# One batch of shared-expert work moved into the last steps of cross attention, its squares given to GpSimd, in a one-core fp32 decoder layer

**Trace summary.** How to read it: one execution, slowest core, us unless ns; L and a number is a source line. 1 busy time by engine, 2 the same in 40 slices (tenths; PEclk the granted TensorE clock), 3 DMA queues, 4 the chain that set the end, 5 groups by cost and what they waited for, 6 DMA issues and landing times.

```text
span 475.0 us, 10493 instructions
## 1 busy us (share of the span) xinstructions
PE 422.4 (89%) x3528; PEld 318.8 (67%) x3543; DVE 328.7 (69%) x933; ACT 221.9 (47%) x430; POOL 262.5 (55%) x382
## 2 busy tenths in 40 slices
PE   5866989999999999999999987979589999999950
PEld 5354556667676676667766566868547899999950
DVE  6755656775877767776864569998745567777764
ACT  1331655553556645554754526565156434444410
POOL 8700764766767647777572615545174775555440
PEclk9975989999999999999999999999779999999995
DMA  8432132222122221225002680000011132225106
GB/s 281 170 98 71 36 94 65 64 58 57 43 70 68 69 68 36 53 66 151 3 3 71 167 376 0 1 2 1 8 50 56 51 84 74 68 70 160 59 35 177
DMA packets 31233, 37.24 MB, mean 78 GB/s; under 512 B 5756, under 2 KB 22812, under 8 KB 30796
## 3 DMA queue, kind: packets, MB, share of 16 engines
q1 hardware_dynamic: 28764, 29.31, 22.2%
q0 software_dynamic: 2416, 7.25, 4.0%
HBM read 14.13 MB, written 9.56 MB: 50 GB/s over the span
## 4 chain that ended last, share of the span: by engine, by line
PE 69%; DVE 14%; SPq 6%; issue 4%; DMA 4%; ACT 2%; DVEq 0%; POOL 0%; POOLq 0%
PE ps L1274 10%; PE ps L1252 9%; PE ps L1289 8%; PE ps L1463 7%; PE ps L1473 6%; SPq L332 5%; PE ps L1229 3%; PE ps L1426 3%; PE ps L1417 3%; PE ps L1224 3%; PE ps L1216 3%; PE ps L1203 3%; DVE cstat L1029 2%; DVE cstat L1057 2%; PE ps L1178 1%
## 5 line engine op out<-in xcount | busy, mean ns | idle before, releaser
L621 ACT ACTIVATE probT<-ps 128x1024 f32<-128x1024 f32 (+3 forms) x128 | 88.2, 702 | 72.8 <-PE ps L1274 72.5
L497 POOL TENSOR_SCALAR_AFFINE_SELECT probT<-probT 128x256 f32<-128x256 f32 x128 | 52.2, 408 | 98.8 <-ACT probT L621 98.6
L788 DVE CUSTOM_DVE_ANT_0 ps<-ps,c_V 128x384 f32<-128x384 f32 (+1 forms) x128 | 78.0, 642 | 15.1 <-PE ps L1252 14.9
L1274 PE MATMUL ps<-big,lstack 98*128 98x512 f32 (+3 forms) x256 | 74.0, 380 | 3.8 <-DMA big<-mT 3.5
L1252 PE MATMUL ps<-lstack,big 96*128 96x128 f32 (+3 forms) x256 | 73.8, 387 | 4.0 <-ACT wB L563 2.1
L1274 PEld LDWEIGHTS ps<-big,lstack 98*128 98x128 f32 x256 | 42.1, 195 | 32.1 <-issue 28.4
L491 POOL TENSOR_TENSOR early<-probT 128x768 f32<-128x768 f32 x32 | 58.4, 1825 | 0.0
L537 POOL DMA_INDIRECT y_tokens<-ystage,y_row x39 | 38.1, 976 | 34.9 <-DVE ystage L1113 33.7
L1252 PEld LDWEIGHTS ps<-lstack,big 96*128 96x128 f32 x256 | 48.8, 209 | 4.6 <-DVE negm L788 1.1
L791 DVE TENSOR_REDUCE negm<-ps 128x2 f32<-128x512 f32 (+1 forms) x48 | 31.8, 687 | 27.7 <-PE ps L1255 17.8
L1289 PE MATMUL ps<-probT,latent 128*32 128x128 f32 (+3 forms) x512 | 48.3, 451 | 0.0
(11 more groups left out here) (199 smaller groups left out, 776.8 us busy)
## 6 DMA issues: line engine op xcount, KB each, us to landing
big<-qhi SPq DMA_DIRECT2D x128, 64.0 KB, 2.0
big<-qlo SPq DMA_DIRECT2D x64, 64.0 KB, 2.0
x_slots<-probT POOLq DMA_DIRECT2D x1, 2515.5 KB, 8.3
xg<-x_slots SPq DMA_DIRECT2D x39, 64.5 KB, 2.0
f_up<-in_wup SPq DMA_DIRECT2D x1, 2304.0 KB, 8.8
f_dn<-in_wdown SPq DMA_DIRECT2D x1, 2304.0 KB, 13.7
probT<-y_tokens SPq DMA_DIRECT2D x4, 512.0 KB, 5.1
value_scratch<-c_V SPq DMA_DIRECT2D x8, 154.0 KB
```

The costliest lines, as they stand in the source:

```text
L497: nc.gpsimd.affine_select(out=probT[:, n % PIECES, :, 0:P], in_=probT[:, n % PIECES, :, 0:P], compare_op=ALU.is_ge, fill=0.0, base=0, patt ...
L621: nc.scalar.activation(probT[:, n % PIECES, :, 0:w], ps[:, 2 + 2 * (n % 2):4 + 2 * (n % 2), 0:w], ACT.Exp).then_inc(s["probs_ready"], 1)
L788: nc.vector.tensor_tensor_reduce(sc, sc, mask_add[:, L - w:L], -1.0, -2.0 * NEG, ALU.add, ALU.min, neg_max[:, u % 2, heads[0], j:j + 1]).t ...
L1274: last = nc.tensor.matmul(ps[:, bank, 0:w], lstack[:, b * L + i * P:b * L + (i + 1) * P], qstack[b % 2][:, h, i * P:L], start=True, stop=True)
```

**Timings so far.**

| what | before |
|---|---|
| median of 3 runs | 475.68 us (475.42 to 476.79) |
| the profiled execution's own time | 476.85 us |
| its span in the profile | 475.0 us |
| mean granted TensorE clock | 0.951 |
| TensorE busy | 422.4 us (89%) |
| TensorE weight load busy | 318.8 us (67%) |
| VectorE busy | 328.7 us (69%) |
| ScalarE busy | 221.9 us (47%) |
| GpSimd busy | 262.5 us (55%) |
| chain that ended last, largest part | TensorE 69%, VectorE 14% |

**Computes.**

```python
def _L0_ffn_ref(x, W_router, W_up, W_down, W_sh_up, W_sh_down):
    B, T, D, H, E, TOPK = (2, 256, 128, 512, 8, 2)
    def sq_relu(x):
        return jnp.square(jax.nn.relu(x))
    x_flat = x.reshape(-1, Dd)
    logits = x_flat @ W_router
    probs = jax.nn.sigmoid(logits)
    topk_probs, topk_idx = jax.lax.top_k(probs, TOPK)
    topk_probs = topk_probs / (jnp.sum(topk_probs, axis=-1, keepdims=True) + 1e-06)
    combine = jnp.zeros((N, E), dtype=x.dtype).at[jnp.arange(N)[:, None], topk_idx].add(topk_probs)
    out = sq_relu(x_flat @ W_sh_up) @ W_sh_down
    for e in range(E):
        h = sq_relu(x_flat @ W_up[e])
        out = out + combine[:, e:e + 1] * (h @ W_down[e])
    return out.reshape(Bb, Tt, Dd)
x = x + _L0_attn_ref(_layernorm(x, axis=-1), ...)
x = x + _L0_xattn_ref(_layernorm(x, axis=-1), ctx_768, ...)
x = x + _L0_ffn_ref(_layernorm(x, axis=-1), ...)
```

**Patch.** The up product of shared batch 0 moves from behind the cross pipeline into its step NT + 2, and the down product of batch 0 into step NT + 5. The squares of batch 0 are made by GpSimd. The choice, the counts and the slots of the first half come one step earlier. Behind the pipeline the down product of a batch now stands directly behind the up product of the same batch. The shared expert uses other PSUM banks, its Relu buffer and the staging tiles lie in memory that an earlier stage has left, and the ring of staging tiles has sixteen in place of eight.

```diff
-        TRANSPOSE_BANK, LOGIT_BANK = (0, 0, 0, 1), (0, 2)
+        TRANSPOSE_BANK, LOGIT_BANK = (0, 0, 0, 5), (0, 6)
+        SHARED_UP_BANKS, SHARED_DOWN_BANK = (2, 3, 4), (1, 7)
-        YR = 8
+        YR = 16
-        ystage = sb_later("ystage", [P, YR, D])
+        ystage = early[:, 0:YR * D].rearrange("p (i d) -> p i d", i=YR)
-        shared_relu_buf = qhi[:, :, :].bitcast(F32)
+        shared_relu_buf = early[:, YR * D:YR * D + HC * L].rearrange("p (c n) -> p c n", c=HC)
...
(GpSimd, behind the cross normalisation)
+            for n in range(HC):
+                pool.wait_ge(s["shared_relu_ready"], n + 1)
+                nc.gpsimd.tensor_tensor(shared_h[0][:, n, :], shared_relu_buf[:, n, :], shared_relu_buf[:, n, :], ALU.mult
+                                        ).then_inc(s["shared_hidden_ready"], 1)
...
(ScalarE, cross pipeline and behind it)
+                if t == NT + 1:
+                    route_exp(0)
                 if t == NT + 2:
-                    route_exp(0)
+                    shared_relu(0)
             root(5)
-            shared_relu(0)
             route_evacuate(2)
             route_evacuate(3)
             route_exp(1)
-            shared(0)
             for b in range(1, B):
                 shared_relu(b)
                 shared(b)
...
(VectorE)
-                if t == NT + 3:
-                    route_choice(0)
...
+                if t == NT + 2:
+                    route_choice(0)
+                if t == NT + 3:
+                    route_slots_first()
                 if t == NT + 4:
-                    route_slots_first()
-                if t == NT + 5:
                     route_shares(0)
             dve.wait_ge(s["cross_out_free"], NT)
             route_stats(1)
             route_norm(1)
+            shared_add(0)
             route_choice(1)
             route_slots_second()
+            shared_add(1)
             route_shares(1)
+            shared_add(2)
...
(TensorE)
-                if t == NT + 4:
+                if t == NT + 3:
                     counts(0)
...
-                if t == NT + 2:
-                    route_logits(0)
...
+                if t == NT + 1:
+                    route_logits(0)
+                if t == NT + 2:
+                    pe.wait_ge(s["ffn_w_in"], 32)
+                    pe.wait_ge(s["cross_shifted"], NT)
+                    shared_up(0)
+                if t == NT + 5:
+                    shared_down(0)
-            pe.wait_ge(s["ffn_w_in"], 32)
             pe.wait_ge(s["cross_out_free"], NT)
             pe.wait_ge(s["slots_ready"], 1)
-            shared_up(0)
             route_transposes(2)
             route_transposes(3)
             route_logits(1)
             shared_up(1)
-            shared_down(0)
+            shared_down(1)
             counts(1)
-            for b in range(2, B):
-                shared_up(b)
-                shared_down(b - 1)
-            shared_down(B - 1)
+            shared_up(2)
+            shared_down(2)
+            shared_up(3)
+            shared_down(3)
             for n in range(ST + 3):
...
                 if n == 1:
                     pe.wait_ge(s["slots_ready"], 2)
+                    pe.wait_ge(s["shared_added"], 3)
```

More of the change, by code:

```diff
@@ L647, in route_evacuate, with shared, shared_relu @@
                 nc.scalar.activation(xnT[:, b * L:(b + 1) * L], ps[:, TRANSPOSE_BANK[b], :], ACT.Copy).then_inc(s["x3nT_free"], 1)
+            def shared(b):
+                for n in range(HC * b, HC * (b + 1)):
+                    act.wait_ge(s["shared_relu_ready"], n + 1)
+                    if b >= 2:
+                        act.wait_ge(s["shared_down_ready"], b - 1)
+                    nc.scalar.activation(shared_h[b % 2][:, n % HC, :], shared_relu_buf[:, n % 4, :], ACT.Square).then_inc(s["shared_hidden_ready"], 1)
+            def shared_relu(b):
+                for n in range(HC * b, HC * (b + 1)):
+                    act.wait_ge(s["shared_up_ready"], n + 1)
+                    if n >= HC:
+                        act.wait_ge(s["shared_hidden_ready"], n - HC + 1)
+                    nc.scalar.activation(shared_relu_buf[:, n % HC, :], ps[:, SHARED_UP_BANKS[n % 3], :], ACT.Relu
+                                         ).then_inc(s["shared_relu_ready"], 1)
             def route_exp(hf):
@@ L891, in _, with shared_add @@
             chain(nc.vector.tensor_scalar(xrow[:, :, D], tile_index[:, 0:NT], float(2 * P), below_sum[:, 0:1], ALU.mult, ALU.add))
+            def shared_add(b):
+                dve.wait_ge(s["shared_down_ready"], b + 1)
+                nc.vector.tensor_tensor(acc[:, b * TB:(b + 1) * TB, :], ps[:, SHARED_DOWN_BANK[b % 2], :].rearrange(
+                    "p (j n) -> p j n", j=TB), acc[:, b * TB:(b + 1) * TB, :], ALU.add).then_inc(s["shared_added"], 1)
             def route_stats(hf):
@@ L1088, in combine @@
                                                acc[:, t, :], ALU.mult, ALU.add).then_inc(s["combined"], 1)
-            shared_add(0)
-            shared_add(1)
             for n in range(ST + 3):
@@ L1100, in _ @@
                 if n == 1:
-                    shared_add(2)
                     shared_add(3)
@@ L1339, in route_logits, with shared_up, shared_down @@
                 last.then_inc(s["logits_ready"], 1)
+            def shared_up(b):
+                for n in range(HC * b, HC * (b + 1)):
+                    if n >= 3:
+                        pe.wait_ge(s["shared_relu_ready"], n - 2)
+                    nc.tensor.matmul(ps[:, SHARED_UP_BANKS[n % 3], :], f_up[:, NE - 1, (n % HC) * P:(n % HC + 1) * P],
+                                     xnT[:, b * L:(b + 1) * L], start=True, stop=True).then_inc(s["shared_up_ready"], 1)
+            def shared_down(b):
+                pe.wait_ge(s["shared_hidden_ready"], HC * (b + 1))
+                if b >= 2:
+                    pe.wait_ge(s["shared_added"], b - 1)
+                for j in range(TB):
+                    for c in range(HC):
+                        last = nc.tensor.matmul(ps[:, SHARED_DOWN_BANK[b % 2], j * P:(j + 1) * P], shared_h[b % 2][:, c, j * P:(j + 1) * P],
+                                                f_dn[:, NE - 1, c, :], start=c == 0, stop=c == HC - 1)
+                last.then_inc(s["shared_down_ready"], 1)
             def counts(hf):
```

**Outcome.** Slower: a run takes 2.8% more time than it did.

| what | before | after |
|---|---|---|
| median, measured together | 476.0 us (475.42 to 476.79) | 489.43 us (488.33 to 492.19) |
| time of the profiled execution | 476.85 us | 488.33 us |
| its span | 475.0 us | 486.5 us |
| TensorE busy | 422.4 us | 427.0 us |
| TensorE idle (span less busy) | 52.6 us | 59.5 us |

The kernel became slower: ratio 1.028, 95% interval 1.0256 to 1.0305. In the two profiled executions 11.5 us were added to the span, 6.9 us as idle time of TensorE and 4.6 us as busy time, although its work is the same. An execution can also fall in a slower state; of all those told of here only one did, that of 492.69 us with the squares moved to ScalarE, and the ratios leave it out.

What follows compares the result with a forecast made beforehand. TensorE was taken to bound the kernel behind the cross pipeline and in the slot loop. Losses of 1.0 us in the pipeline and 4.3 us for the order made 481.0 us; 3 us for the clock made 484.0, range 478.5 to 490.0 us.

Steps and rivals of the forecast that it cites:

- the end of the cross pipeline: Pipeline's last steps: at least 1.3 us gained by moved products, set against one more value product behind the routing; 1.0 us lost.
- the order: Behind the cross pipeline: 8.4 us of waits in batches 1 to 3, less 3.6 us given back; 4.8, say 4.3 us lost.
- the clock: Three new gaps may bring falls of TensorE's clock; about half of them do, at some 2 us each, 3 us more.
- That step: Batches 1, 2 and 3 each wait for their own last Relu, 0.60 us, and four squares, 2.18 us: some 2.8 us each.
- One down product fewer in that stretch: Behind the pipeline one down product less stands there, giving back 3.6 us of the 8.4 us of waits.
- small gaps: Behind the pipeline the new waits absorb existing small gaps, so the loss is 4.3 us instead of 4.8.
- the part inside the cross pipeline: Pipeline's last steps, with batch 0's moved products and the routing of half 0 one step earlier: 1.0 us lost.
- The term for the later value products: Pipeline's end: two value products instead of one wait behind half 0's routing; one costs 2.29 us at half clock.
- The gain: Behind the pipeline batch 0's down product, perhaps 4.5 us, replaces its up product of 5.76 us: at least 1.3 us won.
- The other side: ScalarE's work stays hidden, as if the 8.4 us of gaps did not exist: 472.6 us; chance of faster by over 0.3% 0.10.

**Why the time rose by 2.8%, and where the forecast fell short.**

The forecast was 484.0 us, 8 us slower than before, and 489.43 us was measured, 13.4 us slower. The direction and the main mechanism were right; a second mechanism was not seen, and some sizes were off. At the start of the slot loop, in the two profiled executions, the forecast's terms were 1.0 us for the end of the cross pipeline, 4.3 us for the order and 3 us for the clock, and 3.7, 5.0 and 3.1 us were measured.

**The main cause is TensorE's order behind the cross pipeline.** The down product of a batch now stands directly behind its own up product, so TensorE waits for the last Relu and four squares of ScalarE in each of three batches, where the down product of the batch before used to fill that time. With that order alone put back to the older pattern the kernel took 476.45 us, 13.0 us less than with the change. In the two traces 10.5 us of it lie between the up product of batch 1 and the slot loop (34.48 against 23.98 us); 1.1 us lie ahead of the first half's logits, where the two kernels are alike. The trace of the changed kernel has the waits as brackets on three rows, 2.76 us each, 8.3 us in all; the prediction had 2.8 us each from the lengths of one Relu (0.60 us) and four squares (2.18 us). That step held to 0.1 us in all. One down product fewer in that stretch, moved to the pipeline's end, gave 3.6 us back, as forecast. The further 0.5 us that the waits were to absorb of small gaps didn't come: without the clock's part the way from the up product of batch 1 to the slot loop grew by 5.0 us, not 4.3.

**The clock adds to it.** The prediction took one and a half falls of the clock at 2 us each, 3 us. The trace has two falls: two of the three down products took 5.47 and 5.32 us, the third 3.84 us, so that the falls cost 3.1 us together. That the sum came out is partly luck, as there were more falls and each cost less. With matmuls whose result nobody reads put into the three waits, so that TensorE hardly stood still, all three took 3.84 us and the kernel 485.96 us, 3.5 us less, although the clock now fell in the up product of batch 1 and cost 1.7 us there. So a wait of 2.76 us ahead of TensorE cost 3.8 us on average, and the waiting and the clock make 8.3 + 3.1 - 3.6 = 7.8 us, close to the 8.15 us by which the way from the up product of batch 1 to the slot loop grew in the profile (26.33 to 34.48 us).

**The step that failed is the part inside the cross pipeline.** It was put at 1.0 us lost and measured 3.7 us, read at the start of batch 1's up product (354.55 us before, 358.24 us after); 0.24 us of it was there before the first half's logits. The rest has three terms:

- The prediction reckoned only one more value product behind the routing, about 2.3 us, and didn't name the squares that go to GpSimd, so they had no price. They ran beside VectorE's choice of experts and stretched it from 4.07 to 6.63 us, which is on the path: counts, slots, the residual adds and the last value products all wait for it. With the squares on ScalarE the choice took 4.18 us. Of the 2.5 us between, 1.4 us reached the first product behind the pipeline. In the older order of TensorE the same step from GpSimd to ScalarE took the time from 476.45 to 474.37 us.
- The term for the later value products was nearly right. With the older order and without GpSimd's squares the first product behind the pipeline started 2.2 us later than before, counted from the first half's logits, against 2.3 us assumed.
- The gain was wrong. The prediction let the down product of batch 0 take 4.5 us where the up product had taken 5.76 us, hence 1.3 us won. It took 5.63 us, since the waits for VectorE ahead of it remained and with them the half clock: the granted clock was 0.50 from 348 to 352 us, and the value product in front of it took 2.47 us (2.29 us before, also at half clock). The gain was 0.1 us, and 0.2 us up to the up product of batch 1. Nor did the work moved earlier remove the wait: TensorE stood still for 3.4 us ahead of the counts, against 2.7 us before.

**The other side.** The strongest way to a faster kernel was said to be that ScalarE's work stays hidden behind TensorE, for 472.6 us. It did not stay hidden. With the older order and the squares on ScalarE the kernel took 474.37 us, 0.5% less than the 476.68 us of the kernel before (interval 0.3 to 0.8%); that this is near 472.6 us is partly chance, as the loss up to the up product of batch 1 was 1.9 us there, and not 1.0. What remained of the change was thus worth 2.3 us. The change lost that and 13 us more: 13.0 us to the order of the three other batches and 2.1 us to GpSimd.

**What stays open.** Neither the sixteen staging tiles nor the other banks and buffers were tried alone. The slot loop and the tail took 94.12 us before and 93.78 us after, so there is little for the tiles to explain. Of the 2.3 us gained with the older order and the squares on ScalarE, the trace has 1.3 us between the first half's logits and the slot loop, where the moved products are; the rest lies outside and has no shown cause. Nor was it tried to leave the choice at its old step; how much of the 2.2 us at the pipeline's end that would return isn't known. Why one of three equal waits was not followed by the half clock is open too, and so is why, in the kernels with the older order or the filled waits, the clock fell in the up product of batch 1 with only 0.74 us of idle time shortly ahead.

**What to carry to other kernels.**

Between a product and the one that needs its activation there has to be other work for TensorE, here 2.76 us of it for the last Relu and the four squares; when one batch is taken out of such an alternation, check what now fills the gap for those that remain. A short wait ahead of TensorE can cost more than its length: here 2.76 us cost 3.8 on average. Before work goes to an idle engine, look at what its neighbours do at that moment: GpSimd beside a chain of small two-input VectorE operations on the path made that chain 60% longer, while ScalarE took the same squares at no cost to the path that the trace shows.

**What the runs showed of the hardware.**

- Three waits of 2.76 us, each with 3.6 us or more of work at 1.00 ahead: two of them brought the granted clock to 0.50, one about 1.1 us into the work that followed and one about 0.3 us before it. Each fall added 1.5 to 1.6 us to a down product that otherwise took 3.84 us.
- With the three waits filled by matmuls, none of the three down products was slow. But the clock also fell (0.51 in 358 to 360 us) in the midst of an up product, which took 5.38 us instead of 3.68, with TensorE idle for only 0.74 us in the 9 us before; this was so in two kernels.
- GpSimd's squares (128x512 fp32, four in 4.03 us) held up VectorE operations of 128x64 with both inputs in SBUF, from 0.22 us to 0.71 and 0.96 us. Reduces in the same stretch, with one input, stayed at 0.22 us. The four squares took 1.0 us each, and the four held-up operations ended 1.0 us apart, the last of them 0.1 us behind the last square.
